# First attention layer: a fourth adjacency slot that shares memory with a buffer of the weight split

### Which function is being tuned?

```python
# layer 0, one head
Wh = X @ Ws
e = leaky_relu(Wh @ a[:d] + (Wh @ a[d:]).T, 0.2)
e = where(A > 0, e, -9e15)
x = layernorm(x + softmax(e, axis=1) @ Wh)
# layer 1, four heads of 32 features
h = (x @ W.T).reshape(n, 4, 32)
e = leaky_relu(e_src[:, None, :] + e_dst[None, :, :], 0.2)
e = where((adj == 0)[:, :, None], -inf, e)
x = layernorm(x + einsum('ijh,jhd->ihd', softmax(e, axis=1), h))
```

### What was edited?

A fourth slot is added. Its memory also holds `full`, which is now a view of it, used during the first pass. The first pass's blocks go round in slots 0 to 2 as before; from block 16 on the blocks go round in four slots, 3, 1, 2, 0. Block 16's load waits until the last group has been split; each later load waits for the conversion of the block four before it. Semaphore counts follow the new mapping.

```diff
-ADJS = 3
+ADJS = 4
+OPENING_ADJS = 3
...
-        full = sb("full", [P, 2, GT, W], FP32)
+        full = (adj_sb[OPENING_ADJS][:, 0:2 * GT * W].bitcast(FP32)
+                .rearrange("p (k t w) -> p k t w", k=2, w=W))
...
+        def slot(g):
+
+            return g % OPENING_ADJS if g < nb else (OPENING_ADJS, 1, 2, 0)[(g - nb) % ADJS]
+
+        def loads_until(g):
+            return sum(slot(h) == slot(g) for h in range(g + 1))
...
             def load_adj(g):
                 p, c = divmod(g, nb)
-                if g >= ADJS:
+                if g == nb:
+                    sp.wait_ge(rest_ready, GROUPS)
+                    sp.wait_ge(high_ready, GROUPS)
+                elif g > nb:
                     sp.wait_ge(next_edge_ready, g - ADJS + 1)
-                sp.dma_start(by_strip(adj_sb[g % ADJS]), src[p, c, :, :, :]
-                             ).then_inc(adj_in[g % ADJS], 16)
+                elif g >= OPENING_ADJS:
+                    sp.wait_ge(next_edge_ready, g - OPENING_ADJS + 1)
+                sp.dma_start(by_strip(adj_sb[slot(g)]), src[p, c, :, :, :]
+                             ).then_inc(adj_in[slot(g)], 16)
...
             load_rows(0)
-            for g in range(ADJS):
+            for g in range(OPENING_ADJS):
                 load_adj(g)
             load_residual(0)
             for g in range(blocks):
                 p, c = divmod(g, nb)
                 store_edges(g)
-                if g + ADJS < blocks:
+                if g + OPENING_ADJS < nb:
+                    load_adj(g + OPENING_ADJS)
+                if g + ADJS >= nb and g + ADJS < blocks:
                     load_adj(g + ADJS)
...
             def find_edges(g):
-                act.wait_ge(adj_in[g % ADJS], 16 * (g // ADJS + 1))
+                act.wait_ge(adj_in[slot(g)], 16 * loads_until(g))
...
             def find_next_edges(g):
                 if g >= STORES:
                     dve.wait_ge(edge_stored[g % STORES], 16 * (g // STORES))
-                nc.vector.tensor_scalar(next_edge[g % STORES][:, :], adj_sb[g % ADJS][:, :], 0.0,
+                nc.vector.tensor_scalar(next_edge[g % STORES][:, :], adj_sb[slot(g)][:, :], 0.0,
                                         -ON, ALU.not_equal,
                                         ALU.mult).then_inc(next_edge_ready, 1)
```

More of the change, by code:

```diff
@@ L496, in find_edges @@
                 nc.scalar.activation(tiles_of(edge[g % EDGE_MASKS], 0, ACT_EDGE_TILES),
-                                     tiles_of(adj_sb[g % ADJS], 0, ACT_EDGE_TILES), ACT.Sign,
+                                     tiles_of(adj_sb[slot(g)], 0, ACT_EDGE_TILES), ACT.Sign,
                                      bias=half[:, :], scale=-1.0).then_inc(above_ready, 1)
@@ L563, in find_edges @@
             def find_edges(g):
-                dve.wait_ge(adj_in[g % ADJS], 16 * (g // ADJS + 1))
+                dve.wait_ge(adj_in[slot(g)], 16 * loads_until(g))
                 if g >= EDGE_MASKS:
@@ L567, in find_edges @@
                 nc.vector.tensor_scalar(tiles_of(edge[g % EDGE_MASKS], ACT_EDGE_TILES, JB),
-                                        tiles_of(adj_sb[g % ADJS], ACT_EDGE_TILES, JB), 0.0, BIT,
+                                        tiles_of(adj_sb[slot(g)], ACT_EDGE_TILES, JB), 0.0, BIT,
                                         ALU.is_gt, ALU.mult).then_inc(edge_ready, 1)
```

### What did one profiled run look like?

How to read it: one execution, slowest core, us unless ns; L and a number is a source line. 1 busy time by engine, 2 the same in 40 slices (tenths; PEclk the granted TensorE clock), 3 DMA queues, 4 the chain that set the end, 5 groups by cost and what they waited for, 6 DMA issues and landing times.

```text
span 2547.6 us, 104645 instructions
## 1 busy us (share of the span) xinstructions
PE 2346.0 (92%) x49481; PEld 2326.6 (91%) x49481; DVE 2237.8 (88%) x2243; ACT 2144.3 (84%) x1643; POOL 39.3 (2%) x25
## 2 busy tenths in 40 slices
PE   4999999999999999669999999999999999988986
PEld 4999999999999999569999999999999999988986
DVE  7998888888878888589999999999998999898996
ACT  6998887878877888279999989999998999888784
POOL 0000000000000000000000000000000000000000
PEclk7999999999999999889999999999999999999998
DMA  6999999999999999356765766676667656756653
GB/s 232 334 341 347 369 348 354 360 355 354 348 356 347 363 344 368 108 168 216 234 220 197 225 217 215 204 228 211 211 209 225 225 202 208 232 192 223 224 178 123
DMA packets 296301, 663.56 MB, mean 260 GB/s; under 512 B 59520, under 2 KB 93120, under 8 KB 261056
## 3 DMA queue, kind: packets, MB, share of 16 engines
q1 hardware_dynamic: 295872, 656.88, 73.3%
HBM read 578.03 MB, written 78.81 MB: 258 GB/s over the span
## 4 chain that ended last, share of the span: by engine, by line
PE 30%; ACT 11%; DVE 9%; issue 7%; DMA 0%; POOL 0%; POOLq 0%; DVEq 0%
PE l_bank L1094 16%; ACT l_mask L888 10%; PE l_bank L1091 9%; DVE l_mask L959 3%; DVE l_mask L968 3%; PE l_bank L1084 2%; PE l_bank L1087 2%; ACT l_values L899 0%; DVE l_stats L1009 0%; DVE l_sums L986 0%; ACT l_low L908 0%; DVE l_rest L949 0%; DVE l_sums L995 0%; DVE l_neg L976 0%; ACT l_values L894 0%
## 5 line engine op out<-in xcount | busy, mean ns | idle before, releaser
L888 ACT ACTIVATE l_mask<-l_s_rows,l_t_neg 128x2048 int8<-128x2048 f32 x640 | 1226.7, 1997 | 98.9 <-PE l_bank L1094 80.7
L1091 PE MATMUL l_bank<-l_values,l_edge 128*128 128x66 f16 x12288 | 1094.4, 193 | 56.7 <-DVE l_sums L986 26.0
L1091 PEld LDWEIGHTS l_bank<-l_values,l_edge 128*128 128x128 fp8e4 x12288 | 1079.6, 97 | 49.4 <-DVE l_mask L968 42.9
L1094 PE MATMUL l_bank<-l_values,l_mask 128*128 128x132 f16 x12288 | 1097.0, 221 | 5.1 <-issue 4.9
L1094 PEld LDWEIGHTS l_bank<-l_values,l_mask 128*128 128x128 fp8e4 x12288 | 1083.1, 97 | 17.7 <-issue 17.5
L701 PE MATMUL l_bank<-l_values,l_mask 128*128 128x129 f16 x8192 | 942.3, 221 | 61.7 <-DVE l_neg L584 44.9
L701 PE MATMUL l_bank<-l_values,l_neg 128*128 128x129 f16 x8192 | 941.9, 221 | 0.0
L701 PEld LDWEIGHTS l_bank<-l_values,l_mask 128*128 128x128 fp8e3 (+1 forms) x8192 | 636.5, 99 | 70.4 <-DVE l_neg L584 52.6
L968 DVE SCALAR_TENSOR_TENSOR l_mask<-l_mask,l_edge 128x2048 int32<-128x2048 int32 x256 | 586.2, 2290 | 91.1 <-ACT l_mask L888 64.3
L701 PEld LDWEIGHTS l_bank<-l_values,l_neg 128*128 128x128 fp8e3 (+1 forms) x8192 | 638.7, 99 | 0.0
L488 ACT ACTIVATE l_mask<-l_s_rows,l_t_neg 128x1024 int8<-128x1024 f32 x512 | 545.9, 1138 | 101.5 <-PE l_bank L701 101.1
(11 more groups left out here) (82 smaller groups left out, 631.2 us busy)
## 6 DMA issues: line engine op xcount, KB each, us to landing
l_adj_sb<-adj SPq DMA_DIRECT2D x128, 2048.0 KB, 9.7
l_edge<-edge_bytes SPq DMA_DIRECT2D x256, 1024.0 KB, 5.3
edge_bytes<-l_next_edge SPq DMA_DIRECT2D x128, 512.0 KB, 4.2
l_s_rows<-score_rows SPq DMA_DIRECT2D x16, 1024.0 KB, 9.0
l_feat_t<-x_t SPq DMA_DIRECT2D x8, 512.0 KB, 6.6
l_s_rows<-score_rows SPq DMA_DIRECT2D x8, 512.0 KB, 10.2
l_x_sb<-x SPq DMA_DIRECT2D x8, 512.0 KB, 11.9
x<-l_x_sb SPq DMA_DIRECT2D x8, 512.0 KB, 11.8
```

The source lines that it names most:

```text
L888: last = nc.scalar.activation(tile_of(mask[g % MASKS], t), row_of(p), ACT.Sign, bias=bias_of(g, t), scale=-1.0)
L1091: nc.tensor.matmul(banks[b][:, below_at:below_at + C], lhs(edges), below, start=begin and within == 0, stop=False, skip_group_check=True)
L1094: last = nc.tensor.matmul(banks[b][:, above_at:below_at + C] .rearrange("p (k c) -> p k c", k=2), lhs(pos), both, start=False, stop=end, s ...
```

### How fast was the old version?

| | before |
|---|---|
| time, median of 3 runs | 2549.1 us (2547.22 to 2552.07) |
| profiled execution: its own time, span | 2549.37 us, 2547.6 us |
| granted TensorE clock, mean | 0.972 |
| TensorE matmul, busy | 2346.0 us (92%) |
| VectorE, busy | 2237.8 us (88%) |
| ScalarE, busy | 2144.3 us (84%) |
| first layer's matmuls by mask 1 and mask 2 | 942.3 and 941.9 us, overlapping |
| comparison on ScalarE, first layer | 545.9 us, 512 of 1138 ns |
| conversion of a block on VectorE | 292.6 us, 128 of 2286 ns |
| load of a block, issue to landing | 9.7 us median |

### What did the forecast say?

TensorE was taken to carry the stretch from the second pass on, with its waits behind late loads; 13 us from the second mask and 3 from pass changes made 16, 2549 to 2533 us, range 2522 to 2547 in 8 of 10 cases.

### What happened to the run time?

Run time went down by 1.7%.

| | before | after |
|---|---|---|
| time, median | 2549.56 us (2547.22 to 2552.07, 4 runs) | 2506.52 us (2504.05 to 2507.38, 4 runs) |
| ratio, 95% interval | | 0.9827 (0.9812 to 0.9841) |
| profiled execution: its own time, span | 2549.37, 2547.6 us | 2504.05, 2502.3 us |
| first layer's matmuls, first start to last start | 51.9 to 1039.9 us | 51.8 to 993.5 us |

In the traces TensorE's part of the first layer became 988.0 - 941.7 = 46.3 us shorter; the second layer's matmuls took 1414.2 us before and 1416.0 after.

The account below looks back on a forecast made before the run.

Parts of the forecast that it names:

- That the fourth slot gives enough lead: Load loop from the second pass on: three periods, 22.9 us, leave no slack; a fourth slot adds 7.6 us.
- the usual wait: VectorE's wait for the adjacency, 142.2 us in 84 waits; the added period of 7.6 us was called twice it.
- What the lead is worth: From the second pass on, with TensorE carrying the stretch: 16 us off its waits, 2549 to 2533 us.
- Three terms of the sum: TensorE's waits, 13 of 16.4 us and 3 of 16.5 us to go; its work stood at 7.40 us a block.
- The wait for the second mask: TensorE, 180 to 1036 us: stands 16.4 us for the second mask, of which some 13 should go.
- The wait at the pass changes: TensorE at the seven pass changes: 16.5 us for the banks to be emptied, of which 3 should go.
- The 57.8 ns of a matmul: TensorE, 420 to 545 us: 120.77 us busy for 2089 matmuls, 57.8 ns each, 7.40 us for a block's 128.
- That the DMA would not bind: Transfers at 0.95 busy and 356 GB/s, about 374 when full: expected not to bind before TensorE does.
- That deeper loads might hold up the edge stores: Rival: engines already full, loads queue longer, edge stores behind them delay the conversion; about 2556 us, slower given 0.06.
- That the first pass and the second layer stay as they are: In the first pass only block 16's load moves, a block earlier; the second layer is untouched.

### Why was the prediction right about the cause and wrong about the size?

**The main cause, settled.** The kernel was slower before because each adjacency load was issued too late: the trace shows a load that went out 7.5 us before VectorE was ready for it and was used only after 9.5 us; loads took 9.7 in the median. The fourth slot issues it one block sooner. With the fourth slot kept and only the loads issued one block later, the kernel took 2552.81 us, the time before the change (2552.97 in the runs beside it); with three slots and the conversion done one block earlier, so that the loads go out sooner, it took 2505.53 us, the time after it. So the memory layout, the number of buffers and the order of the slots have no part in it that these runs can show.

**That the fourth slot gives enough lead: right.** The prediction found no slack in the loop of three slots and said that one more period covers the wait. It called that period, 7.6 us, twice the usual wait; it is twice the longest, 3.8 us, and the usual one is 142.2 us in 84 waits, 1.7 us. Even with about 3.5 us of the period's 7.25 taken back the kernel took 2502.82 us.

**What the lead is worth: wrong, and this is the step that failed.** The prediction took TensorE as the engine that sets the pace, with 7.40 us of work per block, and looked for the gain in the two waits that the trace lists for it: 13 us of the 16.4 for the second mask and 3 of the 16.5 at the pass changes, 16 in all. But in the kernel before TensorE did not set the pace; the loop of the loads did, at 7.64 us a block. Four more matmuls a block, about 25 us of work, lengthened the first layer of that kernel by only 3.2 us, but that of the changed kernel by 23.2. When the loop opens, the pace falls to TensorE's own floor, and the gain is the distance of the two paces over the 112 blocks: 7.64 to 7.26 us, 42.6 us, against 43.0 measured.

**Three terms of the sum were mis-sized.** The wait for the second mask went entirely, 16.4 us to 0.6, not 13. The wait at the pass changes went entirely too, 16.5 us where 3 were allowed. The prediction took most of it for the price of emptying the banks, but the emptying was late because VectorE had its data late: with the loads alone put one block later over four slots this wait was back at 18.8 us. At one pass change of the kernel before, VectorE began to empty at 426.46 us, after the end of a conversion, when TensorE had stood idle for 2 us. With ScalarE and VectorE ahead, the banks are emptied while TensorE works on, and a pass change shows 39 or 40 matmuls in each 2 us, as anywhere. And TensorE's busy time was taken as fixed, but the matmuls' own rows fell from 942.3 to 931.2 us, 11.1 us that were not in the sum at all. The 7.40 us of a block held slow clock: at six of the seven pass changes of the kernel before the granted clock fell to 0.50 after more than 2 us of idle time, and after the change at none. At the one before 428 us this cost about 31 matmuls, from 13, 22 and 32 in stretches that hold 20, 39 and 39 at full clock, 1.7 us; six times that is 10 us. 16.4, 16.5 and 11.1 less the 0.6 left make 43.4 of the 46.3 us that the first layer lost; the other 2.9 us stand in no listed wait. Counted over both masks together, from 50 us to the last matmul, TensorE's busy time fell from 948.65 to 933.66 us, 15.0 us, which has room for them.

The 57.8 ns of a matmul in the prediction, read from a stretch with a pass change in it, were no floor: in the same stretch after the change a matmul took 125 us / 2205, 56.7 ns.

The Trainium skill, page "TensorE: Matmul & The Clock Gate", section "Wait — 56ns, not 53.3ns?", puts successive matmuls at the full clock at the columns divided by 2.4 GHz plus about 2.5 ns. An estimate from that page for 129 columns is 56.3 ns, 7.20 us for the 128 of a block; the trace after shows 7.26 and so agrees within 1%. The Trainium skill says on the same page, in "Part 1: The HAM clock gate", that activity releases the throttle and that idling brings it back; the trace before agrees, with a granted clock of 0.50 after 2.5 us without matmuls and 1.00 again after 3.4 us of matmuls at half the clock.

**That the DMA would not bind: right, but with a wrong ceiling.** The prediction divided 356 GB/s by the 0.95 busy share and called 374 the most that it could give. The share is no such measure: from 180 to 300 us the changed kernel moved 388 GB/s at a share of 1.00, and from 465 to 500 us, at a share of 1.02, this:

```profile
DMA packets 4077, 14.24 MB, mean 407 GB/s; under 512 B 193, under 2 KB 1410, under 8 KB 2799
```

The same stretch of time before the change, at a lower pace and with one load of the residual less in it, moved

```profile
DMA packets 2767, 12.87 MB, mean 368 GB/s; under 512 B 176, under 2 KB 176, under 8 KB 1584
```

The page "DMA: Bandwidth & Descriptors" of the Trainium skill, section "Where 436 GB/s comes from", puts the ceiling of the 16 ports at 435 GB/s and the limit of one core at the chip's memory (HBM) at about 358, half of what the memory gives two cores. The 407 GB/s lie below the first, which agrees, and above the second; with one core at work here the measurement decides.

**That deeper loads might hold up the edge stores: it did not come about.** Stores took 6.6 us to land instead of 4.2, and 9.3 in the kernel with half of the added lead, which was no slower. The conversion waited for no store in either.

**That the first pass and the second layer stay as they are: right, within 2 us.** The stretch from 50 to 180 us holds 120.96 us of matmuls after and 119.99 before, and the second layer took 1416.0 us after and 1414.2 before.

### What carries over to other kernels?

When an engine ahead of the busy one waits for data in most of its blocks, ask first whether a loop of load, buffer and release sets the pace: compare the lead, from the issue to the first use, with the time to landing, and if the lead is shorter, what more of it is worth is the distance to the next engine's floor per block, times the blocks. The listed waits of the busiest engine are too small a measure of that, since waits at stage changes and slow clock after them come from the same lateness. Once the lead covers the load, more buffers are worth nothing, and an earlier release of a buffer does as well as another buffer.

### What did the runs show of the hardware that was not expected?

- A TensorE that stood idle for 2.5 us at a pass change then ran about 3.4 us with the granted clock down to 0.50; at the one pass change with 1.7 us of idle time there was no such fall. The length of the idle time alone did not decide it: in the kernel with four slots and the loads one block later, TensorE stood idle for 3.0 us at 919 us and its clock stayed at 1.00.
- The busy share of the DMA engines stayed between 0.95 and 1.00 while they moved from 355 to 388 GB/s over 120 us, and at 1.02 they moved 407 GB/s over 35 us, so a share near 1 did not show that they were full.
- 448 more matmuls in the first layer lengthened the second layer, whose code was the same, by 12.0 and 15.6 us in the executions with a trace. TensorE's idle time there that nothing in the profile explains grew from about 20 us to 36 and 34. Why is open: it was not tried, and what these matmuls show of the pace is read from the first layer for that reason.
